# Sixteen short pieces of wqkv loaded by ScalarE's queue ahead of the identity

## The chip, the cores and the metric

The kernel runs as one program on the 8 NeuronCores of one Trainium2 chip. Every core works on two of the 16 sequences, with its own copy of the weights. The metric is the device time of the slowest core in microseconds (us). The engines are TensorE (PE), VectorE (DVE), ScalarE (ACT), GpSimd (POOL) and SyncE (SP); SP and ACT issue the DMAs of this kernel, each on a queue of its own (q1 for SP, q10 for ACT in the profile).

## The reference

One transformer layer in float32 on x of shape (16, 512, 128), in two halves:

```python
x = x + attn(layernorm(x))      # 16 heads of 8; scores = (q k^T) * D, D[i, j] = gamma_h ** (i - j) for i >= j, else 0
                                # y = scores v; each head normalised; y * gn_w + gn_b; y @ wo.T
x = x + ffn(layernorm(x))       # router over 8 experts, the best 2 kept; silu(x w1_e) w2_e, summed by their weights
                                # and a shared expert: silu(x g) * (x u) @ down, scaled by a sigmoid
```

What matters here is the very start: `q = xn wq^T`, `k = xn wk^T`, `v = xn wv^T`, where xn is the layer-normed x. The three weights stand side by side in one array `wqkv` of 128 x 384 float32 (192 KB).

## The kernel before

The engines' programs are written out by hand, one ordered list for each engine, tied together by semaphores. Each engine works strictly in its list's order.

**Loads.** SP issues, in this order and with no wait between: x of sequence 0 in two halves (`xin`, 128 KB each), `wqkv` (192 KB), `mats` (200 KB of decay factors and masks), x of sequence 1 (256 KB), `state_decay` (224 KB). Then it waits for x of sequence 1 and issues the weights of the second half of the layer, `w1` (into the space of `hh`) first. All of these are issued at line 411. ACT issues one load, the 128 x 128 identity `ident` (64 KB, line 550), on its own queue at the start of its list.

**From x to the first projection.** DVE takes the statistics of x (line 770), POOL the power (line 453), DVE the normed tile `xn` (line 791). PE transposes two tiles with `ident` (line 1160); its first transpose waits for the identity and for `xn`. PE first runs 15 idle matmuls (line 1350, `keep_warm`) and, behind the first two transposes, 4 more; they read a buffer of zeros and keep TensorE working. ACT's next work after the identity is `wqkv_high`: it waits for wqkv and copies it to the rounded form `wqkv_hi`; DVE then makes the remainder `wqkv_lo` (line 752); ACT copies the transposed x to `xT_hi`. Only then can PE start the projections (lines 1171 and 1173). From there DVE makes `qt` (line 799, which also needs `mats`) and the rest follows.

**DVE's order here** is wqkv_low, norm1(0, 1), x_low(0, 0), stats1(1, 0) (which waits for x of sequence 1), q_decay(0, 0).

Everything behind this point (scores, states, output projection, experts) is unchanged and is a long chain in which PE is nearly always busy.

Of the kernel before, what the change touches and what calls it, by code (L numbers as in the profile page):

```python
# [12 lines left out]
P = 128  # L13
# [90 lines left out]
def preln_layer_kernel(nc, x_d, wqkv_d, wo_d, w1_d, w2_d, rw_d, gn_d, decay_d, ident_d, mats_d, sel_d, out_d):  # L104
# [10 lines left out]
    with ctx:  # L115
        def sb(name, shape, dt=f32):
            return ctx.enter_context(nc.sbuf_tensor(name, shape, dt))

        def sem(name):
            return ctx.enter_context(nc.semaphore(name))  # L120
# [18 lines left out]
        w1_lo = sb("w1_lo", [P, 10 * F], f32r)  # L139
        mhalf = sb("mhalf", [P, NT])  # L140
        warm = sb("warm", [P, 1])
        idle_in = sb("idle_in", [P, 3 * P], mybir.dt.bfloat16)
        carriers = sb("carriers", [P, 4, SEQ, 2])

# [116 lines left out]
        x_loaded = [sem(f"x_loaded{n}") for n in range(SEQ + 1)]  # L261
        ident_loaded = sem("ident_loaded")
        wqkv_loaded = sem("wqkv_loaded")
        mats_loaded = sem("mats_loaded")
        tables_loaded = sem("tables_loaded")
        w1_loaded = sem("w1_loaded")
# [265 lines left out]
        def _(act):  # L532
# [14 lines left out]
                nc.scalar.dma_start(out_v[s][:, t // 2, t % 2], res[:, s, t]).then_inc(out_stored, 16)  # L547

            def load_ident():
                nc.scalar.dma_start(ident[:], ident_d).then_inc(ident_loaded, 16)  # L550

            def x_high(s, h):
# [112 lines left out]
            act.wait_ge(pool_mhalf, 1)  # L665
            nc.scalar.activation(warm[:], mhalf[:, 0:1], ACT.Silu).then_inc(act_warm, 1)
            load_ident()
            wqkv_high()
            x_high(0, 0)
# [844 lines left out]
```

## Time and profile before

| | us |
|---|---|
| median of 3 runs | 75.76 |
| lowest, highest | 75.5, 76.48 |
| the profiled execution, its own time | 75.57 |
| span of its slowest core (core 2) | 73.7 |
| spans of the eight cores | 72.6 to 73.7 |
| PE busy in that span | 65.4 (89%) |
| DVE, ACT, POOL busy | 55.4, 40.7, 34.6 |

The span runs from the first to the last instruction of a core; the device time lies 1.9 us above it in this execution. The profile page counts 2432 packets on q1 and 288 on q10, and the DMA engines are busy mainly in the first quarter of the span. The share of busy DMA engines counts packets under way, so a value near or above 1 with few GB/s means packets that are open and hardly move. The trace holds all eight cores, and any of them can be asked.

### The profile page before, as it was taken

The numbers are of one execution on the slowest core, as the hardware profiler recorded it, in microseconds if no ns is written. First come the engines' busy times: TensorE is split into PE (matmuls) and PEld (weight loads), VectorE is DVE, ScalarE is ACT, GpSimd is POOL, SyncE is SP. The second block draws the span as 40 slices with busy tenths as digits, with TensorE's granted clock in tenths as the row PEclk, the third lists the DMA queues.
The fourth block names the chain that finished last, engine by engine and source line by source line (L and its number), as shares of the span: only waits on it lengthen the run. The fifth ranks groups of instructions, "written<-read, shape, count | busy, mean of one in ns | idle before, by whom it ended". The sixth has DMA issues, their size and how long they took to land.

```text
span 73.6 us, 2221 instructions; the slowest of 8 cores (72.6 to 73.7 us)
## 1 busy us (share of the span) xinstructions
PE 65.4 (89%) x827; PEld 53.6 (73%) x827; DVE 55.4 (75%) x237; ACT 40.7 (55%) x111; POOL 34.6 (47%) x50
## 2 busy tenths in 40 slices
PE   3995799989999769999799999999999999999900
PEld 2433696776778556887488898999988989999800
DVE  1281999998969969799868379894999961884960
ACT  6203269919684299420737999255748389365400
POOL 6433055794997088625003003300386008889950
PEclk9999999999999999999999999999999999999998
DMA  0979179740000000000000000000000200020022
GB/s 3 192 130 276 61 198 269 124 169 0 13 0 0 9 0 0 4 9 0 0 9 0 0 0 0 0 0 4 9 0 0 71 0 0 0 71 0 0 71 76
DMA packets 2730, 3.26 MB, mean 44 GB/s; under 512 B 544, under 2 KB 2464, under 8 KB 2720
## 3 DMA queue, kind: packets, MB, share of 16 engines
q1 hardware_dynamic: 2432, 3.00, 16.0%
q10 hardware_dynamic: 288, 0.13, 0.6%
q8 instruction: 6, 0.10, 0.6%
q14 instruction: 4, 0.03, 0.2%
HBM read 2.60 MB, written 0.52 MB: 42 GB/s over the span
## 4 chain that ended last, share of the span: by engine, by line
PE 72%; DVE 12%; DMA 7%; issue 2%; ACT 2%; SPq 1%
PE bank L1342 22%; DMA wqkv<-in_wqkv 7%; PE bank L1150 7%; PE bank L1151 6%; PE bank L1152 6%; PE bank L1251 5%; PE bank L1278 5%; PE bank L1294 3%; PE bank L1208 3%; PE bank L1224 3%; PE bank L1308 2%; PE bank L1180 2%; PE bank L1319 2%; PE bank L1171 2%; DVE kt L821 1%
## 5 line engine op out<-in xcount | busy, mean ns | idle before, releaser
L1342 PEld LDWEIGHTS bank<-w,hh 128*128 128x128 f32 x144 | 17.4, 192 | 0.6
L1342 PE MATMUL bank<-w,hh 128*128 128x128 f32 x144 | 17.8, 275 | 0.0
L645 ACT ACTIVATE hh<-bank 128x512 f32<-128x512 f32 x16 | 9.2, 602 | 3.8 <-PE bank L1152 3.6
L992 DVE SCALAR_TENSOR_TENSOR res<-bank,cw,res 128x128 f32<-128x128 f32 x24 | 8.2, 341 | 3.6 <-PE bank L1342 3.6
L483 POOL TENSOR_TENSOR accs<-accs 128x256 f32<-128x256 f32 x7 | 5.1, 731 | 10.8 <-DVE accs L992 6.2
L466 POOL TENSOR_TENSOR sm<-sm,mats 128x512 f32<-128x512 f32 x7 | 8.9, 1282 | 1.5 <-ACT sm L534 1.5
L654 ACT ACTIVATE accs<-bank,cw 128x128 f32<-128x128 f32 x21 | 6.2, 369 | 2.3 <-PE bank L1342 2.2
L575 ACT ACTIVATE qbd<-qt,mats 128x256 f32<-128x256 f32 x13 | 6.0, 507 | 1.9 <-DVE qt L799 1.8
L1150 PE MATMUL bank<-x2T_hi,w_hi 128*128 128x512 f32 x16 | 6.9, 433 | 0.0
L1151 PE MATMUL bank<-x2T_lo,w_hi 128*128 128x512 f32 x16 | 6.3, 395 | 0.0
L1152 PE MATMUL bank<-x2T_hi,w_lo 128*128 128x512 f32 x16 | 6.3, 393 | 0.0
L1350 PE MATMUL bank<-idle_in 128*128 128x384 bf16 x19 | 5.1, 440 | 1.1 <-DVE idle_in L999 1.1
L476 POOL TENSOR_TENSOR rs<-ve,mhalf 128x2 f32<-128x2 f32 x4 | 2.8, 700 | 7.1 <-DVE ve L914 7.1
L827 DVE TENSOR_TENSOR sm<-bank,mats 128x512 f32<-128x512 f32 x9 | 6.0, 683 | 0.0
L992 DVE SCALAR_TENSOR_TENSOR accs<-bank,cw,accs 128x128 f32<-128x128 f32 x17 | 5.8, 342 | 0.0
L1224 PE MATMUL bank<-vbd,kt 128*64 128x64 f32 (+1 forms) x64 | 3.9, 238 | 1.0 <-DVE kt L821 1.0
L1224 PEld LDWEIGHTS bank<-vbd,kt 128*64 128x64 f32 (+1 forms) x64 | 2.8, 134 | 2.6 <-ACT vbd L534 1.1
L1350 PEld LDWEIGHTS bank<-idle_in 128*128 128x128 bf16 x19 | 2.3, 128 | 3.2 <-issue 1.9
L1278 PE MATMUL bank<-sm,vbd 64*32 64x128 f32 x256 | 4.6, 273 | 0.1
L471 POOL TENSOR_TENSOR grs<-gve,mhalf 128x1 f32<-128x1 f32 x2 | 1.1, 568 | 7.4 <-DVE gve L890 7.4
L1208 PE MATMUL bank<-qbd,kT 32*64 32x256 f32 x128 | 4.5, 387 | 0.0
L1278 PEld LDWEIGHTS bank<-sm,vbd 64*32 64x32 f32 x256 | 3.6, 105 | 0.7 <-issue 0.5
(119 smaller groups left out, 147.5 us busy)
## 6 DMA issues: line engine op xcount, KB each, us to landing
hh<-in_w SPq DMA_DIRECT2D x1, 640.0 KB, 4.7
w<-in_w SPq DMA_DIRECT2D x1, 576.0 KB, 6.2
out<-res SPq DMA_DIRECT2D x3, 128.0 KB, 1.7
xin<-in_x SPq DMA_DIRECT2D x2, 128.0 KB, 2.7
xin<-in_x SPq DMA_DIRECT2D x1, 256.0 KB, 5.7
state_decay<-in_decay SPq DMA_DIRECT2D x1, 224.0 KB, 5.9
mats<-in_mats SPq DMA_DIRECT2D x1, 200.0 KB, 5.5
wqkv<-in_wqkv SPq DMA_DIRECT2D x1, 192.0 KB, 5.0
```

What stands on the lines that cost most here:

```text
L466: nc.gpsimd.tensor_tensor(weighed(s, p, g), weighed(s, p, g), rep(causal, 2 * HQ), ALU.mult).then_inc(pool_s, 1)
L645: nc.scalar.activation(out, bank("up", s, n)[:, :], ACT.Silu).then_inc(act_silu, 1)
L654: nc.scalar.activation(accs[:, t % 2, n, :], tile(bank("down", s, t, g), n), ACT.Copy, scale=cw[:, s, t, e:e + 1]).then_inc(act_moe, 1)
L992: nc.vector.scalar_tensor_tensor(acc, y, w, acc, ALU.mult, ALU.add).then_inc(dve_moe, 1)
L1150: nc.tensor.matmul(out, w_hi, x_hi, start=True, stop=False)
L1151: nc.tensor.matmul(out, w_hi, x_lo, start=False, stop=False)
L1152: return nc.tensor.matmul(out, w_lo, x_hi, start=False, stop=True)
L1208: last = nc.tensor.matmul(by_head(out), kT[rows, s, own], qbd[rows, s, :, own], start=True, stop=True)
L1224: ins = nc.tensor.matmul(out.rearrange("p (q j d) -> p q j d", q=2, j=PAIRS), kt[keys, s, n, rows], diag_of(s, n, r, half), start=start, s ...
L1278: last = nc.tensor.matmul(by_head(bank("y", s, p, c)[rows, (t % 2) * PAIRED:(t % 2) * PAIRED + PAIRED]), vbd[keys, s, t, j, rows], weighed ...
L1342: mm = nc.tensor.matmul(tile(bank("down", s, t, g), n), tile(hh[:, s, e, :], t), tile(w2, e), start=True, stop=True)
L1350: nc.tensor.matmul(banks[WARM_BANK][:, 0:3 * P], idle_in[:, 0:P], idle_in[:], start=True, stop=True)
```

## The change

ACT's queue gets one more DMA, ahead of the identity. It reads 16 rows of wqkv (every eighth row), 8 float32 values of each (32 bytes), into a new buffer `touched` of 16 x 8 that nothing reads, with a semaphore that nothing waits for. The later load of the whole wqkv stays as it is, as does everything else; on the other engines the lists are the same.

```diff
@@ tiles
         warm = sb("warm", [P, 1])
+        touched = sb("touched", [16, 8])
         idle_in = sb("idle_in", [P, 3 * P], mybir.dt.bfloat16)
@@ semaphores
         wqkv_loaded = sem("wqkv_loaded")
+        touch_loaded = sem("touch_loaded")
         mats_loaded = sem("mats_loaded")
@@ ScalarE's program
             def load_ident():
+                nc.scalar.dma_start(touched[:], wqkv_d[0:P:8, 0:8]).then_inc(touch_loaded, 16)
                 nc.scalar.dma_start(ident[:], ident_d).then_inc(ident_loaded, 16)
```

## Rows read from the trace of the kernel before

**Rows 1.** Spans of the cores and their granted TensorE clock.

```profile
core 0: 73.3 us, clock 0.995
core 1: 72.6 us, clock 0.994
core 2: 73.7 us, clock 1.000
...
core 5: 72.8 us, clock 1.000
```

**Rows 2.** Chain of waits, core 2, its start: start us, us, what.

```profile
1.64 5.46 DMA wqkv<-in_wqkv
7.09 0.02 issue
7.12 0.53 ACT wqkv_hi L534
7.65 0.02 issue
7.67 0.57 DVE wqkv_lo L752
8.24 0.04 issue
8.28 0.38 PE bank L1171
```

**Rows 3.** Chain of waits, core 1, its start.

```profile
1.11 4.98 PE bank L1350 x15
6.09 0.43 PE bank L1160 x2
6.52 0.90 PE bank L1350 x4
7.42 0.19 PE bank L1171
```

**Rows 4.** Timeline, ACT, core 2: start us, us, instruction [idle before it].

```profile
0.86 0.37 ACTq L550 DMA_DIRECT2D ident<-in_ident  x1
2.02 0.20 ACT L666 ACTIVATE warm<-mhalf 128x1 f32<-128x1 f32 x1
7.12 0.52 ACT L534 ACTIVATE wqkv_hi<-wqkv 128x384 fp32r<-128x384 f32 x1 [4.89 <-DMA wqkv<-in_wqkv]
```

**Rows 5.** Timeline, core 2, DVE and PE ahead of the first projection.

```profile
3.19 0.48 DVE L770 BATCH_NORM_STATS2 st<-xin 128x6 f32<-128x128 f32 x2 [2.14 <-DMA xin<-in_x]
...
5.88 0.63 PE L1160 MATMUL bank<-ident,xn 128*128 128x128 f32 x2
...
6.31 1.10 PE L1350 MATMUL bank<-idle_in 128*128 128x384 bf16 x4
```

**Rows 6.** DMA issues, core 2: KB each, median us from issue to landing.

```profile
xin<-in_x SPq DMA_DIRECT2D x2, 128.0 KB, 2.7
...
wqkv<-in_wqkv SPq DMA_DIRECT2D x1, 192.0 KB, 5.5
ident<-in_ident ACTq DMA_DIRECT2D x1, 64.0 KB, 2.8
```

**Rows 7.** Busy time by stretch, core 2: PE, PEld, DVE, ACT, POOL; PEclk, DMA share, GB/s.

```profile
0.00:3.30 3.30, 2.19 (x7) 1.03 (x8) 0.33 (x2) 1.49 (x2) 2.13 (x7) 1.00 0.35 99
3.30:5.00 1.70, 1.70 (x7) 0.83 (x6) 1.49 (x12) 0.00 (x0) 0.70 (x1) 1.00 0.80 54
5.00:8.30 3.30, 2.43 (x11) 1.19 (x9) 1.29 (x5) 0.81 (x2) 0.70 (x1) 1.00 0.81 231
```

**Rows 8.** Timeline, DVE, core 5: the wait for the third load of x.

```profile
8.43 0.49 DVE L770 BATCH_NORM_STATS2 st<-xin 128x6 f32<-128x128 f32 x2 [0.46 <-DMA xin<-in_x]
8.84 0.41 DVE L799 TENSOR_TENSOR qt<-bank,mats 128x256 f32<-128x256 f32 x1
```

**Rows 9.** Timeline, DVE, core 2: the same place.

```profile
9.74 0.42 DVE L799 TENSOR_TENSOR qt<-bank,mats 128x256 f32<-128x256 f32 x1 [0.28 <-PE bank L1180]
```

**Rows 10.** Busy time by stretch, core 2, from 2.5 us on; columns as in rows 7.

```profile
2.50:3.00 0.50, 0.50 (x3) 0.17 (x2) 0.00 (x0) 0.00 (x0) 0.22 (x1) 1.00 1.11 362
...
3.50:4.00 0.50, 0.50 (x4) 0.19 (x2) 0.42 (x5) 0.00 (x0) 0.00 (x0) 1.00 1.24 49
```

## Prediction

> **What bounds the kernel now.** I read the spans of all cores first, because the metric is the slowest of them. They lie between 72.6 and 73.7 us at practically full clock [rows 1], so 1.1 us separate the best core from the one that is timed. The chain of waits then tells what the slowest core does differently. On core 2 it begins with the load of wqkv: issued at 1.64 us, 5.46 us under way, then the copy on ACT, the remainder on DVE and at 8.28 us the first projection on PE [rows 2]. On core 1 the chain does not touch wqkv at all. It begins with PE's own idle matmuls and transposes, which end at 7.42 us, and the first projection follows at once [rows 3]. So one core waits for a weight and the other has reached the floor of the start. The difference of the two starts is 8.28 - 7.42 = 0.86 us; the difference of the spans is 1.1 us, and behind the start PE is nearly always busy. What is won before the first projection therefore reaches the end almost whole, but only down to that floor.
>
> Why is wqkv late? The stretches of core 2 show it. Between 2.5 and 3.0 us the core reads 362 GB/s; between 3.5 and 4.0 us the DMA engines hold as many packets as before (share 1.24) and move 49 GB/s [rows 10]. Over 3.3 to 5.0 us it is 54 GB/s, after that 231 GB/s [rows 7]. In SP's order this is the place where wqkv follows the two halves of x. So the first reads of wqkv hang for some 1.7 us. Whether they hang because these addresses are read for the first time, or because of what the chip's memory is doing at that moment, the rows do not say, and on this the whole result rests.
>
> **The change part by part.**
>
> *One more DMA issue on ACT.* The issue of the identity takes 0.37 us from 0.86 us on [rows 4]; the touch takes its place and the identity goes out about 0.37 us later, near 1.25 us. ACT's instructions are not held: its warm-up runs at 2.02 us, and then ACT idles 4.89 us for wqkv [rows 4]. Cost on ACT 0. If that idle were gone, 0.37 us would be the price.
>
> *The identity lands later.* Now it lands at 0.86 + 2.8 = 3.7 us [rows 4, 6]; with the issue alone, at about 4.0 us. PE needs it for the transposes, whose matmuls start at 5.88 us behind the 15 idle ones [rows 5]. That leaves 2.2 us now and 1.8 us after. Cost 0 unless the identity is held for more than that. What covers it is the statistics and the norm of x, which begin only at 3.19 us [rows 5].
>
> *Sixteen packets of 32 bytes.* 512 bytes against the 512 KB of the two halves of x, wqkv and the identity. As volume this is nothing. Their cost is in how long they stay open. The lower bound is nothing. The upper bound comes from the nearest pair of rows: a wqkv load lands 5.5 us after its issue where a half of x takes 2.7 us [rows 6], so an engine that must first open wqkv can be held for up to 2.8 us. I take 0 for their effect on x, nearer to the row of the identity, which went through the same engines beside x in 2.8 us [rows 6].
>
> *What it may give.* If the hang belongs to the first read of wqkv, the touch meets it early, beside the loads of x. At best the slow stretch goes: 1.7 us at 54 GB/s move what 231 GB/s would move in 0.4 us, so wqkv lands 1.3 us earlier [rows 7]. On core 2 that is 5.8 us instead of 7.1. ACT and DVE then finish wqkv_lo near 6.9 us, but the idle matmuls behind the transposes end at 6.31 + 1.10 = 7.41 us [rows 5], so the first projection moves from 8.28 to 7.41: 0.87 us. The next thing that is late is x of sequence 1: on core 5, where wqkv came early, DVE waits 0.46 us for it and starts `qt` at 8.84 us [rows 8], against 9.74 us on core 2 [rows 9]. Both say 0.9 us; the best core's span allows 1.1 us at the most [rows 1]. The lower bound of the gain is 0: it is the value where the hang is not of this kind.
>
> The Trainium skill's page "HBM Reference" (section Latency) has the access to HBM at 0.2 us on average and 2 us at high load. By that rule the hang would be load, as it comes right behind 362 GB/s, and a read of 32 bytes beforehand would cure nothing: the gain would be 0 and not 0.9 us. The trace agrees with it as to size; the fall to 49 GB/s with the packets still open [rows 10] is seen either way.
>
> *Sum.* I take 0 for the gain as well as for the costs: 75.57 - 0 + 0 = 75.6 us for the profiled execution's own time, 0.2 us below the median of the three runs (75.76). The gain and the loss of nothing are about equally far from the rows; I take nothing because two things must hold for a gain (the hang is tied to the address, and it can be paid beside the loads of x for free), and only one has to fail.
>
> **The rivals.**
>
> *The touch helps.* The hang is that of a first access and is over, or nearly, when the true load comes. For it speaks that the hang starts with wqkv, not with the burst: x is read at full rate just before [rows 10]. Against it speaks that the rows of the burst before the hang are those of the highest rate, so load explains it too. Time: 75.57 - 0.9 = 74.7 us, and 74.5 us if the slowest core comes down by the whole 1.1 us.
>
> *The touch holds the engines, mildly.* The same hang is met early, but each engine has to sit through it before it goes on with x. The Trainium skill's page "DMA: Bandwidth & Descriptors" (section Issuing engines are not separate DMA queues) says that DMAs of several issuing engines run on the same 16 DMA engines and interleave, so the touch has no path of its own. In rows: x lands later by d. The statistics at 3.19 us, the transposes at 5.88, the idle matmuls to 7.41 us all move by d [rows 5], and the first projection, now at 8.28 us [rows 2], is reached once d is over 0.87 us. On core 1, which has no such room, all of d counts at once [rows 3]; its span is 1.1 us shorter. For d between 0.9 and 2.4 us this costs 0 to 1.5 us; in its middle, at d = 1.6 us, 0.7 us: 76.3 us.
>
> *Slower by more than 2%.* The same mechanism, from d = 2.4 us on: 2.4 - 0.87 = 1.5 us, which is 2% of 75.57. At the bound d = 2.8 us from above it costs 1.9 us: 77.5 us. The place is the load of the first half of x and, behind it, PE's list, which stands still between the 15 idle matmuls and the transposes. For it: PE's order is fixed and nothing else could fill the gap. Against it: wqkv itself would then no longer hang, and x would have to be held longer than wqkv is held now. The granted clock is 1.00 in all these stretches [rows 7]; a longer pause of PE would put it at risk, but no row shows a pause there of that length, so I price none.
>
> *It does not do what it says.* The touch goes out at 0.86 us and the load of wqkv at 1.64 us [rows 2, 4]; with only 0.8 us between, a hang of 1.7 us may be met by both, and the touch saves at most the lead. This would be a gain of 0 to 0.8 us, between forecast and first rival, and I share it between them.
>
> **How the numbers follow.** Forecast, no effect to be seen: 0.45, at 75.6 us. The touch helps: 0.35, at 74.7 us. It holds the engines mildly: 0.14, at 76.3 us. Over 2% slower: 0.04. Over 2% faster would need more than the 1.1 us between the slowest core and the best one, thus a lower floor for all cores: 0.02. A change of 2%, 1.5 us, is about what a measurement of this kernel can tell from none. So faster 0.02, within 2% 0.94, slower 0.04. The range reaches from 74.6 us, which takes in most of the first rival, to 76.4 us, which takes in the forecast up to about the highest of the three runs before and half of the mild loss. Cases of both signs hold a third to a half of the chance; the forecast's own range is 75.3 to 76.0 us.
>
> **What would show it.** In the profile of the changed kernel: the GB/s from 3.3 to 5.0 us on every core, still near 54 if I am right and above 150 if the touch helps; the landing of wqkv, on the slowest core still near 5.5 us after its issue if I am right, near 4.2 us (5.8 - 1.64) if the first rival holds; the start of DVE's statistics, at 3.2 us if x is not held; the identity's landing, near 4.0 us, and over 5.9 us only if the touch blocks its own queue; the chain of waits of the slowest core, beginning with wqkv as now, or with the idle matmuls as on core 1. The prediction is wrong in its central step if all cores lose the slow stretch, and wrong in its sign if the transposes start after 6.8 us.

## The result and the profile after

The changed kernel takes 74.97 us (median of 6 runs, 74.55 to 75.23), the kernel before 75.78 us in the same comparison. The ratio is 0.9907 with a 95% interval of 0.9881 to 0.9933: 0.9% faster, less than 2% but clear of the noise. Repeated on two other chips the same kernel gave 0.9954 (0.9932 to 0.9976) and 0.9931 (0.9910 to 0.9953). Some executions are disturbed (over 1.5% longer than the fastest of the same kernel, or with four of the cores behind the others at a lower clock); the ratios and intervals leave them out, the medians and single times do not. The prediction's 75.6 us stood for "no effect". The measured time lies within its range of 74.6 to 76.4 us, but below the 75.3 to 76.0 us that it named for the forecast itself, and its central step does not hold.

The spans of cores 0 to 3, which answer to [rows 1]; cores 4 to 7 lie at 72.4 to 72.8 us:

```profile
core 0: 72.9 us, clock 1.000
core 1: 72.8 us, clock 0.990
core 2: 73.0 us, clock 1.000
core 3: 72.3 us, clock 0.995
```

Core 2 was the slowest at 73.7 us; it still is, at 73.0 us, with core 0 close behind. Its DMA issues after (KB each, median us from issue to landing), for [rows 6]:

```profile
xin<-in_x SPq DMA_DIRECT2D x2, 128.0 KB, 2.7
xin<-in_x SPq DMA_DIRECT2D x1, 256.0 KB, 6.1
mats<-in_mats SPq DMA_DIRECT2D x1, 200.0 KB, 5.9
wqkv<-in_wqkv SPq DMA_DIRECT2D x1, 192.0 KB, 4.2
ident<-in_ident ACTq DMA_DIRECT2D x1, 64.0 KB, 4.1
touched<-in_wqkv ACTq DMA_DIRECT2D x1, 0.5 KB, 2.7
```

wqkv lands 4.2 us after its issue instead of 5.5, and the identity 4.1 instead of 2.8. On this core they have changed places: 1.3 us less for the one, 1.3 us more for the other. Over the eight cores the mean of wqkv falls from 4.76 to 4.16 us and that of the identity rises from 2.55 to 3.41 us, but not core by core: on core 5 wqkv lands after 3.7 us instead of 4.4 with the identity at 2.6 instead of 2.5. ACT's timeline on the same core, for [rows 4]:

```profile
0.86 0.39 ACTq L552 DMA_DIRECT2D touched<-in_wqkv  x1
1.29 0.44 ACTq L553 DMA_DIRECT2D ident<-in_ident  x1
2.03 0.20 ACT L669 ACTIVATE warm<-mhalf 128x1 f32<-128x1 f32 x1
5.89 0.52 ACT L536 ACTIVATE wqkv_hi<-wqkv 128x384 fp32r<-128x384 f32 x1 [3.66 <-DMA wqkv<-in_wqkv]
```

The copy of wqkv starts at 5.89 us instead of 7.12, the identity goes out at 1.29 us instead of 0.86. The slow stretch is still there but less deep on this core, 117 GB/s instead of 54 [rows 7]; over the eight cores it is 50 to 179 GB/s, 108 on average, where it was 54 to 115, 82 on average (stretch, busy time of the engines, clock, DMA share, GB/s):

```profile
3.30:5.00 1.70, 1.70 (x7) 0.83 (x6) 1.43 (x11) 0.00 (x0) 0.50 (x1) 1.00 0.77 117
```

And what is late next, in DVE's timeline on core 2, for [rows 8, 9]:

```profile
8.70 0.49 DVE L773 BATCH_NORM_STATS2 st<-xin 128x6 f32<-128x128 f32 x2 [0.85 <-DMA xin<-in_x]
9.11 0.41 DVE L802 TENSOR_TENSOR qt<-bank,mats 128x256 f32<-128x256 f32 x1
```

DVE now waits 0.85 us for x of sequence 1, and `qt` starts at 9.11 us instead of 9.74. Of the 1.2 us by which wqkv is earlier, 0.63 us are left here, and 0.7 us in the span of the core (73.7 to 73.0 us). Its chain of waits no longer begins with wqkv but with this load (start us, us, what):

```profile
2.58 6.10 DMA xin<-in_x
...
9.51 0.34 DVE xT_lo L755
...
9.99 0.36 PE bank L1153
```

Core 0, at 72.9 us, begins with x as well, the second half of sequence 0, which lands at 5.2 us there and makes the transposes wait until 6.62 us. Only core 7 still waits for `wqkv_lo` before its first projection (0.30 us); before, six cores did.

### The profile page after: what moved, and what is told of

The parts are those of the page before. It is cut to its first block, busy times and chain, and to the rows that moved or that the text cites. A ratio compares the mean times of both kernels' runs of the same rounds, so it can differ in the third digit from the quotient of the medians.

```text
span 73.0 us, 2222 instructions; the slowest of 8 cores (72.3 to 73.0 us)
## 1 busy us (share of the span) xinstructions
PE 66.1 (91%) x827; PEld 53.9 (74%) x827; DVE 55.4 (76%) x237; ACT 40.7 (56%) x111; POOL 34.6 (47%) x50
## 4 chain that ended last, share of the span: by engine, by line
PE 69%; DVE 13%; DMA 8%; issue 3%; SPq 2%; ACT 1%
PE bank L1345 22%; DMA xin<-in_x 8%; PE bank L1153 7%; PE bank L1155 6%; PE bank L1154 6%; PE bank L1254 5%; PE bank L1281 5%; PE bank L1297 3%; PE bank L1211 3%; PE bank L1227 3%; SPq L413 2%; PE bank L1311 2%; PE bank L1322 2%; DVE kt L824 1%; DVE xn L794 1%
## 5 line engine op out<-in xcount | busy, mean ns | idle before, releaser
L1353 PE MATMUL bank<-idle_in 128*128 128x384 bf16 x19 | 5.8, 484 | 1.1 <-DVE idle_in L1002 1.1
L773 DVE BATCH_NORM_STATS2 st<-xin 128x6 f32<-128x128 f32 x8 | 1.9, 283 | 3.2 <-DMA xin<-in_x 3.2
```

Source lines behind the costliest of these rows:

```text
L1353: nc.tensor.matmul(banks[WARM_BANK][:, 0:3 * P], idle_in[:, 0:P], idle_in[:], start=True, stop=True)
```

## The experiments

Two theories were set against each other, with a third beside them. **A, the address:** the first read of wqkv hangs, and the touch has it done early. **B, the place of the identity:** the touch only pushes the identity's issue from 0.86 to 1.29 us; its 64 KB then stand behind or beside wqkv and no longer ahead of it. **C, the queue:** some DMA, whatever it reads, has to go ahead on ACT's queue. "Landing" is the time from issue to landing; its mean is taken over the eight cores of one profile, read from each core's DMA issues. Each ratio is to the kernel before on the same chip, but of the kernel before there is only one profile, from the first chip.

| kernel | identity issued | wqkv's landing, mean | ratio, 95% interval |
|---|---|---|---|
| before | 0.86 | 4.76 | |
| the change | 1.29 | 4.16 | 0.9907 (0.9881 to 0.9933) |
| same, second chip | 1.29 | 4.06 | 0.9954 (0.9932 to 0.9976) |
| touch of the identity, second chip | 1.28 | 4.20 | 0.9959 (0.9934 to 0.9985) |
| touch behind, second chip | 0.86 | 4.72 | 0.9985 (0.9964 to 1.0006) |
| identity late, second chip | 2.26 | 3.79 | 1.0212 (1.0154 to 1.0271) |
| wait for the idle buffer, third chip | 1.08 | 4.49 | 0.9976 (0.9945 to 1.0006) |
| wait for the first clearing, third chip | 1.86 | 4.45 | 0.9984 (0.9940 to 1.0028) |
| the change with the statistics moved, third chip | 1.28 | 4.36 | 1.0379 (1.0320 to 1.0438) |
| queues swapped, third chip | 1.64, by SP | 3.24 | 0.9963 (0.9937 to 0.9989) |
| the change, last chip | 1.29 | 4.30 | 0.9931 (0.9910 to 0.9953) |
| wait for a pad, last chip | 1.29 | 4.14 | 0.9941 (0.9920 to 0.9963) |
| identity made on the chip, last chip | none | 3.81 | 0.9927 (0.9899 to 0.9954) |
| two touches, last chip | 1.76 | 4.17 | 0.9933 (0.9911 to 0.9956) |

**The change once more**, as yardstick of the second chip. No edit.

> The changed kernel once more, as the yardstick for the runs beside it. Every theory: ratio to before 0.99 (0.987 to 0.995), wqkv lands 3.7 to 4.6 us after its issue on the eight cores.

0.9954: the gain is there, smaller than on the first chip.

**The touch reads the identity's array.**

```diff
-                nc.scalar.dma_start(touched[:], wqkv_d[0:P:8, 0:8]).then_inc(touch_loaded, 16)
+                nc.scalar.dma_start(touched[:], ident_d[0:P:8, 0:8]).then_inc(touch_loaded, 16)
```

> The same sixteen 32-byte pieces, but read from the identity's array instead of wqkv. Theory A (the address: wqkv's first read is made early): the gain is gone, ratio 1.00, wqkv lands 4.4 to 5.5 us after its issue as before. Theory B (the queue: any DMA ahead of the identity pushes the identity's packets back and wqkv gets in ahead of them): ratio 0.99 as with the change, wqkv lands 3.7 to 4.6 us after its issue.

The same gain as the change beside it, 0.9959 against 0.9954, and wqkv lands as early (3.9 to 4.7 us). wqkv's addresses were not touched. Theory A falls. Core 2 of this run:

```profile
wqkv<-in_wqkv SPq DMA_DIRECT2D x1, 192.0 KB, 4.0
ident<-in_ident ACTq DMA_DIRECT2D x1, 64.0 KB, 2.9
touched<-in_ident ACTq DMA_DIRECT2D x1, 0.5 KB, 2.2
```

**The touch behind the identity.**

```diff
-                nc.scalar.dma_start(touched[:], wqkv_d[0:P:8, 0:8]).then_inc(touch_loaded, 16)
                 nc.scalar.dma_start(ident[:], ident_d).then_inc(ident_loaded, 16)
+                nc.scalar.dma_start(touched[:], wqkv_d[0:P:8, 0:8]).then_inc(touch_loaded, 16)
```

> The identity first, then the touch of wqkv. Theory A: the touch goes out 0.37 us later and meets wqkv's addresses that much later; some two thirds of the gain stay, ratio about 0.993, and the landing of wqkv is on average 0.4 us earlier than before. Theory B: the identity is where it was before, so no gain, ratio 1.00.

wqkv is still touched ahead of its load (the touch is issued at 1.27 us, the load at 1.64), and the gain is gone: 0.9985, landing 4.72 us on average. Again B and not A. The rate from 3.3 to 5.0 us is 88 to 154 GB/s over the cores, 122 on average; the change on the same chip has 89 to 162, 129 on average. So the mean rate of that stretch, which differs as much between chips (108 on the first), does not tell the two apart. ACT's timeline on core 2:

```profile
0.86 0.38 ACTq L552 DMA_DIRECT2D ident<-in_ident  x1
1.27 0.45 ACTq L553 DMA_DIRECT2D touched<-in_wqkv  x1
```

**The identity late, no touch.**

```diff
+                act.wait_ge(act_warm, 1)
                 nc.scalar.dma_start(ident[:], ident_d).then_inc(ident_loaded, 16)
```

> No touch; ScalarE issues the identity only after its warm-up instruction, at about 2.2 us instead of 0.86 us. Theory A: ratio 1.00, wqkv lands 4.4 to 5.5 us after its issue. Theory B: the identity is pushed back further than with the change, the gain is as large or larger, ratio 0.985 to 0.99, wqkv lands 3.5 to 4.5 us after its issue; the identity itself lands before 5.9 us.

The landing of wqkv falls to 3.79 us, the lowest with a loaded identity behind x and wqkv on these queues, as B says. The time is 2.1% longer, which no theory had expected; both were wrong on the price. The chain of waits of core 2 (start us, us, what) shows the first part of the reason:

```profile
2.26 5.21 DMA ident<-in_ident
7.47 0.04 issue
7.52 0.44 PE bank L1161 x2
7.96 0.91 PE bank L1351 x4
8.87 0.22 PE bank L1172
```

The identity lands at 7.47 us, not before 5.9; on all eight cores the transposes wait for it, 0.61 to 2.13 us. And PE pays a second time. On core 2, between the idle matmuls and the transposes it stands still for 2.00 us, and in the stretch that follows its granted clock is down (PE timeline, then the stretch from 8 to 12 us):

```profile
7.52 0.44 PE L1161 MATMUL bank<-ident,xn 128*128 128x128 f32 x2 [2.00 <-DMA ident<-in_ident]
```

```profile
8.00:12.00 4.00, 4.00 (x22) 3.65 (x21) 2.12 (x8) 1.58 (x4) 0.78 (x1) 0.57 0.53 157
```

A mean of 0.57 means nearly all of it at the lower of the two levels, 1.2 GHz. The first projection's matmul has 0.22 us of the chain here, while the run with the identity made on the chip, below, shows the same one at full clock with 0.12 us.

The slowest core is not this one (74.5 us) but core 1 (74.6 us), whose granted clock reads 1.00 throughout. Its transposes waited only 0.90 us. Yet its matmuls take as long as those of core 2 at the lower level, 0.21 us each in its chain:

```profile
6.99 0.69 PE bank L1161 x2
7.68 1.28 PE bank L1351 x4
8.96 0.21 PE bank L1172
```

Core 3 does the same at a clock of 1.00. The four cores with such slow matmuls (1, 2, 3, 6) span 74.4 to 74.6 us, the other four 73.2 to 73.6 us, although all of these waited longer than core 1 (1.05 to 1.45 us). So the second payment is about 1 us and decides the slowest core. Why those four and not the others, and why the clock view shows it on two of them only, is not shown.

**A wait for VectorE's first memset.**

```diff
+                act.wait_ge(dve_idle, 1)
                 nc.scalar.dma_start(ident[:], ident_d).then_inc(ident_loaded, 16)
```

> No extra DMA; ScalarE waits for VectorE's first memset before it issues the identity, at about 1.1 us instead of 0.86 us (the change issues it at 1.29 us). Theory B (only the identity's place in time counts): more than half of the change's gain, ratio 0.996 to 0.998, mean landing of wqkv 4.2 to 4.5 us after its issue. Theory C (what counts is that some DMA, of whatever address, goes ahead on ScalarE's queue and wakes it or the engines): ratio 1.00, landing of wqkv 4.7 us.

Landing 4.49 us and ratio 0.9976, both inside what B gave; but the ratio does not exclude 1, and the landing has no profile of the kernel before on this chip beside it (single cores here: 4.2 to 5.1 us; before, on the first chip: 4.4 to 5.5 us). No DMA goes ahead, so the landing speaks against C, but weakly.

**A wait for GpSimd's first clearing.**

```diff
+                act.wait_ge(pool_vclear, 1)
                 nc.scalar.dma_start(ident[:], ident_d).then_inc(ident_loaded, 16)
```

> No extra DMA; ScalarE waits for GpSimd's first clearing of vbd, so the identity is issued at about 1.9 us. Theory B: wqkv lands 3.8 to 4.1 us after its issue, but the identity lands at 6 to 6.7 us, behind the need of the transposes at 5.9 us; ratio 1.00 to 1.015, between the change and the run with the identity at 2.2 us. Theory C: wqkv lands 4.7 us after its issue, ratio over 1.00 by the late identity alone.

The landing is 4.45 us, not 3.8 to 4.1. The nearest profile with the issue at 1.29 us on this chip has 4.36 us (the next experiment), so the later issue brings nothing more here. The single runs split: five near 75.2 us, the others 75.9 to 77.9 us, a median over all of 76.06 us against 75.6 before; the ratio of 0.9984 lacks five of the long ones and flatters this kernel. In the profiled one (76.52 us) core 2 is the slowest, at 74.7 us. Its identity lands at 7.0 us, its transposes wait 0.97 us, and its matmuls behind are as slow as those of core 1 in the run before, again at a granted clock of 1.00.

**VectorE's statistics of x of sequence 1 moved back**, on top of the change.

```diff
             x_low(0, 0)
-            stats1(1, 0)
             q_decay(0, 0)
             x_low(0, 1)
+            stats1(1, 0)
```

> The change, and VectorE takes the statistics of x of sequence 1 behind q_decay(0, 0) and x_low(0, 1) instead of ahead of them. If x of sequence 1 is what the start waits for after the change (up to 0.4 us on five of the eight cores), ratio 0.990 to 0.993 where the change has 0.9954 on this chip; if it is not, no difference from the change.

It was meant to take away the wait of 0.85 us. (The 0.9954 in the expectation was measured on the second chip, not on this one.) It is 3.8% slower (1.0379, interval 1.0320 to 1.0438). DVE's timeline on core 5, the norms of sequence 1, in the changed kernel on the second chip and then here:

```profile
11.71 1.12 DVE L794 TENSOR_SCALAR xn<-xin,mv,rs 128x128 f32<-128x128 f32 x4
```

```profile
12.22 2.10 DVE L794 TENSOR_SCALAR xn<-xin,mv,rs 128x128 f32<-128x128 f32 x4 [0.16 <-POOL rs L455]
```

The same four instructions take 2.09 to 2.10 instead of 1.11 to 1.12 us, on all eight cores. What they run into is GpSimd's weighting of scores, on the same core in the changed kernel and then here:

```profile
12.70 3.81 POOL L468 TENSOR_TENSOR sm<-sm,mats 128x512 f32<-128x512 f32 x3 [1.02 <-ACT sm L536]
```

```profile
12.97 3.78 POOL L468 TENSOR_TENSOR sm<-sm,mats 128x512 f32<-128x512 f32 x3 [0.78 <-ACT sm L536]
```

Without the move the norms ended at 12.83 us and GpSimd began at 12.70 us, when the last norm was already running. It began 0.99 us behind the first norm; now it begins 0.75 us behind it. That the norms start 0.5 us later on core 5 is not the point: on cores 1 and 3 they start within 0.06 us of the old time and take 2.10 us all the same, and the distance to GpSimd shrinks by 0.24 us on every core. So the last norm is now caught under a GpSimd instruction of over a microsecond. The delay of 1 us reaches PE as an idle time, and behind it the clock falls (PE's timeline, then the stretch 16 to 20 us):

```profile
16.34 0.58 PE L1153 MATMUL bank<-wqkv_hi,xT_hi 128*128 128x256 f32 x1 [1.31 <-DVE xT_lo L755]
```

```profile
16.00:20.00 4.00, 3.66 (x40) 2.66 (x40) 3.05 (x10) 1.60 (x3) 0.98 (x2) 0.50 0.02 8
```

The clock stays down until 22 us on this core. Cores 2 and 7, where no matmul behind the idle time is slow, span 73.9 and 74.7 us, the slowest two, 4 and 5, 76.9 and 76.8 us: much of the 3.8% is the clock. So whether the wait for x of sequence 1 is the next bound could not be settled by this run. The Trainium skill's page "SBUF — State Buffer" (section Who interferes with whom) says that VectorE in some of its modes and GpSimd share one pair of ports, which the first of them holds for its whole instruction while the other stands fully blocked; this trace agrees, 2.10 against 1.12 us for the same work.

**The queues swapped.** ACT loads all of wqkv, SP the identity in wqkv's place.

```diff
-            load(wqkv[:], wqkv_d, wqkv_loaded)
+            load(ident[:], ident_d, ident_loaded)
...
-                nc.scalar.dma_start(ident[:], ident_d).then_inc(ident_loaded, 16)
+                nc.scalar.dma_start(wqkv[:], wqkv_d).then_inc(wqkv_loaded, 16)
```

> ScalarE's queue loads the whole of wqkv (issued at 0.86 us) and SyncE loads the identity in wqkv's place in its order (issued at 1.64 us). Theory B: wqkv lands early, at 4 to 5 us, the identity at 5.5 to 6.5 us and the halves of x up to 1 us later; the transposes become the bound of the start: ratio 0.99 to 1.01. If the slow stretch belongs to wqkv's addresses it moves forward with wqkv into the loads of x; if it belongs to the time, the rate from 3.3 to 5.0 us stays under 120 GB/s.

wqkv, issued at 0.86 us beside x, lands on average 3.24 us later, at 4.1 us and so 2.3 us earlier than before. It did not hang there. The rate from 3.3 to 5.0 us is 106 to 214 GB/s over the cores, 154 on average. The expectation had it under 120 if the slow stretch belongs to the time, and only one core of the eight is; nor did the stretch move forward with wqkv into the loads of x. So this run does not settle whose the stretch is; what speaks against wqkv's addresses are the two runs with the touch changed. The kernel gains little (0.9963; 2 of its 14 runs, at 76.6 us, are not in it), since now x is late, the second half of sequence 0 on the core shown. The chain of waits of the slowest core of the profiled execution (76.60 us), core 0:

```profile
1.17 4.46 DMA xin<-in_x
5.63 0.02 issue
5.65 0.49 DVE st L770 x2
```

**The change as yardstick of the last chip.**

> The changed kernel as the yardstick for this chip. Every theory: ratio 0.990 to 0.996.

0.9931.

**The wait alone, at the change's own time.** VectorE clears a second buffer that nothing reads, and ACT waits for it.

```diff
+            nc.vector.memset(pad[:], 0.0).then_inc(dve_idle, 1)
...
+                act.wait_ge(dve_idle, 2)
                 nc.scalar.dma_start(ident[:], ident_d).then_inc(ident_loaded, 16)
```

> No extra DMA. VectorE clears a second, unused buffer and ScalarE waits for it, so that the identity is issued at about 1.3 us, where the change issues it (1.29 us). Theory B (only the identity's place in time counts): the same as the change, ratio 0.990 to 0.996, mean landing of wqkv 4.0 to 4.3 us after its issue. Theory C (a DMA in front is needed as well): ratio 0.998 to 1.00, landing 4.5 us or more.

ACT's timeline on core 2 shows the identity at the time of the change, with nothing ahead of it:

```profile
1.29 0.37 ACTq L552 DMA_DIRECT2D ident<-in_ident  x1
```

0.9941 against 0.9931 for the change, wqkv's landing 4.14 against 4.30 us. The touch as such adds nothing that shows; the delay of 0.43 us brings the whole gain within the intervals. C falls with A.

**The identity made on the chip.**

```diff
+            nc.vector.memset(ident[:], 0.0).then_inc(dve_idle, 1)
...
+            pool.wait_ge(dve_idle, 2)
+            nc.gpsimd.affine_select(out=ident[:], in_=ident[:], pattern=[[-1, P]], compare_op=ALU.not_equal, fill=1.0,
+                                    base=0, channel_multiplier=1).then_inc(ident_loaded, 16)
...
-                nc.scalar.dma_start(ident[:], ident_d).then_inc(ident_loaded, 16)
+                pass
```

> No load of the identity at all: VectorE clears the buffer and GpSimd writes the ones behind its two clearings of vbd, at about 3 us. Theory B in the form that the identity's packets take wqkv's place: wqkv lands as early as with the identity at 2.26 us, 3.6 to 4.0 us after its issue, and the identity is never late; ratio 0.988 to 0.993. If the identity's volume does not matter, but something about the delay of ScalarE's queue does: landing 4.7 us, ratio 1.00.

Landing 3.81 us, ratio 0.9927: with no load of the identity at all the kernel gains no more than with the change. GpSimd's instruction takes 0.29 us at 2.75 us, where it was idle. The chain of waits of core 2 now has the form of [rows 3]:

```profile
6.09 0.43 PE bank L1164 x2
6.52 0.82 PE bank L1354 x4
7.34 0.12 PE bank L1175
```

**Two touches.**

```diff
+                nc.scalar.dma_start(touched2[:], wqkv_d[0:P:8, 0:8]).then_inc(touch_loaded, 16)
```

> Two touches of wqkv ahead of the identity, which is issued at about 1.75 us. Theory B: wqkv lands 3.8 to 4.1 us after its issue, but the identity lands at 5.5 to 6.3 us, so that the transposes are late on some cores: ratio 0.995 to 1.01, no better than one touch. Theory A (the address): two touches are as good as one or better, 0.990 to 0.995.

0.9933, as one touch, with wqkv's landing at 4.17 us (3.8 to 4.1 expected). It neither helps nor shows on the ratio the loss that B thought possible; but two of its eleven runs, at 76.2 and 76.7 us, are not in that ratio. In the first of them, which was profiled, the chain of core 0 (74.4 us, the slowest) goes through an identity that lands at 6.66 us, and the matmuls behind it take 0.21 us each, as on core 1 of the late identity.

## Why the prediction was right or wrong

- *What bounds the kernel:* right as to wqkv. The slowest core's chain began with it; with wqkv earlier, the span fell by 0.7 us, and nothing behind the start gave it back. The floor was set too high: the first projection of core 2 was to start at 7.41 us at best and starts at 7.13 us, on the other cores at 6.73 to 7.62 us (PE's timeline; core 1 before, in the same view, 7.23 us).
- *The issue on ACT and the identity's landing:* the issue was at 1.29 us as forecast (near 1.25). The landing was expected near 4.0 us; on core 2 it is at 5.4 us, still ahead of the transposes at 5.99 us. Cost 0 was right, with 0.6 us of room and not 1.8.
- *The step that failed* is this same term, "the identity lands later", read for its cost alone. It asked only whether a later identity hurts. That 64 KB ahead of wqkv could be what made wqkv late, and that a later identity could be a gain, was in no term and in no rival. The runs show in its place that this delay is the gain: the same delay without a touch gives 0.9941 beside the change's 0.9931, and the touch without the delay 0.9985. All the gain, 0.5 to 0.9% as measured on three chips, hangs on it.
- *The sixteen packets:* no cost, right. DVE's first statistics start at 3.45 us on core 2 against 3.19 [rows 5], but over the eight cores at 3.10 us on average against 3.15; the statistics of the second half of x start at 4.23 against 4.20 us on average, though at 5.22 us on core 0.
- *What it may give:* the size was good and the reason wrong. wqkv was to land at 5.8 us at best, and did (1.64 + 4.2); `qt` was to come to 8.84 us, a gain of 0.9 us. It came to 9.11 us: the 8.84 us were those of core 5 [rows 8], where x of sequence 1 lands 5.8 us after its issue, but on core 2 it takes 6.1 us, before and after the change. I gave this outcome 0.35, and the mechanism behind it is not what works here: a touch of other addresses does the same. The sign that I had named for it, wqkv landing near 4.2 us on the slowest core, came true all the same, so that sign could not tell the two mechanisms apart; the other, a rate above 150 GB/s from 3.3 to 5.0 us, came true on two cores of eight.
- *The sum* took 0 for the gain. Measured: 0.8 us between the medians of that comparison (75.78 and 74.97), 0.6 us between the two profiled executions (75.57 and 74.96). That the range held it is owed to its lower end, which was there for a rival with another mechanism; it is luck as far as the cause goes.
- *That the hang is load and not the address:* half of it is borne out. An early touch of wqkv alone (the touch behind the identity) leaves the landing at 4.72 us, so the lateness is not cured at these addresses; the load itself was not varied. The inference that the change then gives nothing was wrong, because the change does a second thing.
- *The two rivals in which the touch holds the engines:* not seen. The pause of PE that they feared came in an experiment, from the identity's side, and there the matmuls of four cores ran at the lower rate, which I had left without a price; it was about 1 us.
- *The rival that it does not do what it says* came true in its title only. It had the hang met by both the touch and the load, and nothing shows that; what the change does instead is to delay the next DMA on its queue by 0.43 us.

Still open is why so little volume costs so much. 64 KB are 0.2 us at 362 GB/s [rows 10], yet wqkv lands 0.5 to 1.0 us earlier with them out of the way. A reading that fits is that whoever is late falls deeper into the slow stretch. The Trainium skill's page "DMA: Bandwidth & Descriptors" (section Queues, rings and completion order) has each DMA engine take turns between the queues for which it has work, packet by packet; the trade of 1.3 us between the two loads on core 2 is as this would have it, but on core 5 wqkv gained 0.7 us for 0.1 us of the identity's, and no run here tests it. What makes the stretch slow at all was not tried. Whether the landing falls evenly with the delay cannot be told either: it is 4.49, 4.06 to 4.36, 4.45 and 3.79 us at issues of 1.08, 1.29, 1.86 and 2.26 us. The second figure comes from six profiles, the others from one each, so a scatter of 0.3 us has to be allowed for.

## What to carry to other kernels

An added instruction that seems to do something clever also delays all that stands behind it in its queue. Before believing in the clever part, put a plain wait of the same length in its place. In a start where several loads compete, a small load that is needed late should be issued late, but not so late that it falls behind the bulk; here the room was some 0.6 us, and making the identity on an idle engine took the risk away at the same gain. A reorder that removes a wait has to be read against what the other engine does at the new time.

## What the hardware showed that I had not expected

- A pause of TensorE of 2.00 us, behind steady idle matmuls, was followed by a stretch of 4 us at a mean granted clock of 0.57; one of 1.31 us, behind a stretch with gaps, by 4 us at 0.50. The length of the pause alone does not decide: before the change pauses of 0.87 and 1.06 us cost nothing, nor did 1.45 us on core 4 of the late identity, while 0.61 and 0.90 us on cores 3 and 1 of that run were followed by slow matmuls.
- A granted clock of 1.00 in the profile does not prove full speed. On five cores (1 and 3 of the late identity, 2 of the wait for the first clearing, 0 of the swapped queues and of the two touches) it reads 1.00 while matmuls take 0.21 us instead of 0.12 until about 10 us. All but core 3 are the slowest core of their execution.
- VectorE's norm of four tiles went from 1.12 to 2.10 us when GpSimd's tensor operation began before the last of the four, and stayed at 1.12 us when it began 0.24 us later.
- Behind the first burst of loads the rate from 3.3 to 5.0 us is 42 to 214 GB/s, in every variant and on every core; on core 2 of the kernel before it is 362 GB/s ahead of it [rows 10] and 231 GB/s behind it [rows 7].
